# Gaps of 64, 128 and 256 bytes between SBUF tiles, in a cross-attention and feed-forward kernel on one core

## The chip, the cores and the metric

The kernel runs on one core of one Trainium2 chip. The metric is the device time of one execution in microseconds (us). Three runs of the kernel before gave 652.24, 652.51 and 652.98 us, with a median of 652.51 us. One more execution was profiled; it took 652.58 us.

## What is computed

`x` and `ctx_4096` are 8 batches of 128 rows by 512 channels. The kernel computes a cross-attention on the normalised `x` and adds it, and then a feed-forward layer with signed weights and routed channel scales, and adds that. Cut to what matters:

```python
def _L0_xattn_ref(latents, context, Wq, Wk, Wv, Wo):      # latents = layernorm(x)
    hidden_states = jnp.concatenate([context, latents], axis=1)
    q = (latents @ Wq).reshape(b, q_len, 4, 8, 128)       # 4 key heads, 8 query heads for each
    k = (hidden_states @ Wk).reshape(b, kv_len, 4, 128)
    v = (hidden_states @ Wv).reshape(b, kv_len, 4, 128)
    scores = jnp.einsum('bqhgd,bkhd->bhgqk', q, k) * scale
    attn = softmax(scores)
    out = jnp.einsum('bhgqk,bkhd->bqhgd', attn, v)
    return out.reshape(b, q_len, 4096) @ Wo

x = x + _L0_xattn_ref(_layernorm(x), ctx_4096, ...)
# ffn: out = xf * in_scale @ sign(weight).T * out_scale + bias, scales from a softmax over 8 experts
x = x + _L0_ffn_ref(_layernorm(x), ...)
```

## The kernel before

Every large operand is kept as a pair of float32r tiles, a high part (index HI) and a low part (index LO) that holds the rest, and each product is computed as three: high by high, and the two mixed ones. All products go into PSUM banks of 512 fp32 columns. A product reads two operands from SBUF. The stationary one (128 x 128) comes in through a weight load of its own, which the profile lists as PEld; the moving one (512 columns, or 256 in the scores) is streamed by the matmul itself, PE. TensorE loads the stationary operand of the next product while the current one streams.

The program has three parts. First come the projections of keys and values, and the first query heads (L1676 and L1620, up to about 124 us). Then follow 64 steps: 4 key heads, 2 quads of 4 query heads for each, and 8 batches in each quad. The eighth quad (from about 571 us) has steps of another form, since the feed-forward layer is woven into it. A tail of feed-forward work ends the program.

A step of the first seven quads stands on TensorE in this order (`step` in the TensorE block):

- `attend` (L1783): 6 products of 512 columns, attention weights times values. `vg` is stationary; `p_high` and then `p_low` move.
- `scores` for two heads (`product`, L1620): 6 products of 256 columns. `qT` is stationary, `kg` moves.
- `q_product` (L1744): 6 or 12 products of 512 columns for the queries of the next quad. `wq_ring` is stationary; `xT` moves in four kinds of these products and `x_sum`, a sum of parts of it, in the three others.
- `scores` for the two other heads: 6 products of 256 columns.
- `project_out` (L1818; in the eighth quad L1799 and L1803 too): 12 products of 512 columns, the output projection. `oT` is stationary, `wo_pair` moves.

Each block begins with waits on semaphores. The products inside it mostly have none. VectorE, ScalarE and GpSimd make the operands of later steps meanwhile, and SyncE issues the transfers.

Nothing schedules the program: its order is the order of the code. Tiles are placed in SBUF in the order in which `sb(...)` names them, each directly behind the last. The two stacks `pre` and `att` begin at the same place and share the space behind `gateT`, and `fin` shares it inside `att`. All slices that a product reads within a tile start at whole multiples of 512 bytes from the tile's start, so that the remainder of a distance by 512 depends on the two tiles alone.

Of the kernel before, what the change touches and what calls it, by code (L numbers as in the profile page):

```python
# [27 lines left out]
def xattn_ffn(nc, x, ct, wq, wk, wv, wo, ffn_wt, ffn_b, gate_t, cs, out):  # L28
# [6 lines left out]
    P = 128  # L35
# [22 lines left out]
    es = ExitStack()  # L58
    with es:
        def sb(stack, name, shape, dt=fp32):  # L60
            return stack.enter_context(nc.sbuf_tensor(name, shape, dt))
# [19 lines left out]
        acc = sb(es, "acc", [P, B, D])  # L81


        wq_ring = sb(es, "wq_ring", [P, 3, 2, 2, 2 * P], f32r)
        raw_a = sb(es, "raw_a", [P, HC, D])
        raw_b = sb(es, "raw_b", [P, QH, D])
# [29 lines left out]
        with ExitStack() as att:  # L116
            p_turned1 = sb(att, "p_turned1", [P, NB, QH, 32])
            with ExitStack() as fin:


                yf = sb(fin, "yf", [P, 2, D])
                yT = sb(fin, "yT", [P, 2, HC, T])
                z_pair = sb(fin, "z_pair", [P, 2, 2, HC, T], f32r)
                oscale = sb(fin, "oscale", [P, OS, D])

            x_sum = sb(att, "x_sum", [P, 3, 2, HC // 2, 512], f32r)
            q_tmp = sb(att, "q_tmp", [P, 2, 2, 512])
            qT = sb(att, "qT", [P, 2, QH, B * T], f32r)  # L130
            wo_pair = sb(att, "wo_pair", [P, 2, QH, D], f32r)

            kg = sb(att, "kg", [P, 2, 2, KEYS], f32r)
            vg = sb(att, "vg", [P, 2, 2, KC, P], f32r)
            prob = sb(att, "prob", [P, 2, 2, KEYS])
            p_turned0 = sb(att, "p_turned0", [P, NB, QH, 32])
            p_high = sb(att, "p_high", [P, QB, KC, QH * 32], f32r)
            r_all0 = sb(att, "r_all0", [P, P * QH])
            p_low = sb(att, "p_low", [P, 2, QB, KC, QH * 32], f32r)
            oT = sb(att, "oT", [P, 2, QH, T], f32r)  # L140
            gbias = sb(att, "gbias", [P, 1])
            gfac = sb(att, "gfac", [P, B])
            gsum = sb(att, "gsum", [P, 1])
            grec = sb(att, "grec", [P, 1])
            route3 = sb(att, "route3", [P, P])
            routeT = sb(att, "routeT", [P, T], f32r)
# [1903 lines left out]
```

## Time and profile before

| what | value |
|---|---|
| median of three runs | 652.51 us (652.24 to 652.98) |
| profiled execution, whole time | 652.58 us |
| its span, first to last instruction | 650.8 us |
| TensorE busy | 643.4 us, 99% of the span, 3243 products |
| weight loads busy | 540.8 us, 83% |
| VectorE, GpSimd, ScalarE busy | 481.7, 406.1, 372.1 us |

The profiled execution is 1.8 us longer than its span, and 0.07 us above the median of the runs. Products are pipelined, and their ends are modelled: a product of 512 columns counts as 390 ns of busy time while its successor starts about 228 ns after it. A busy share of 99% therefore says that products are always under way, and not that none of that time could be saved. What a product costs is read from the timeline: a row gives the start of a block and the number of its products, and the next row the start of the next block. The difference of the starts, divided by the number, is called the spacing here. The granted clock of TensorE is the higher of its two levels, 2.4 GHz, in this profile; at one column a clock, 512 columns take 213.3 ns and 256 take 106.7 ns.

### The profile page before, as it was taken

How to read it: one execution, taken by the hardware profiler on the slowest of the kernel's cores; microseconds unless marked ns; L12 is line 12 of the kernel's file. 1: busy time of each engine (PE TensorE's matmuls, PEld its weight loads, DVE VectorE, ACT ScalarE, POOL GpSimd, SP SyncE). 2: the span in 40 equal slices, each digit the busy share in tenths (PEclk: the TensorE clock that was granted, in tenths of full speed). 3: DMA queues.
4: the chain of work that ended last, by engine and by line, in shares of the span. 5: the costliest groups of instructions: out<-in, count | busy, mean ns of one | idle time of the engine just before them, and what ended most of it. 6: DMA issues, size and time to landing. Idle time of an engine off the chain costs nothing.

```text
span 650.8 us, 10949 instructions
## 1 busy us (share of the span) xinstructions
PE 643.4 (99%) x3243; PEld 540.8 (83%) x3243; DVE 481.7 (74%) x909; ACT 372.1 (57%) x917; POOL 406.1 (62%) x322
## 2 busy tenths in 40 slices
PE   8999999999999999999999999999999999999997
PEld 6888888888888888888888888888888888878876
DVE  5742233678887788778877887888788778988866
ACT  4443323765576557646755575567556755566643
POOL 5556673485595459545954585467546757894586
PEclk9999999999999999999999999999999999999999
DMA  8948546677878787777777777787778777776502
GB/s 276 372 181 294 220 186 218 227 275 252 272 260 279 245 283 268 265 254 274 266 258 259 265 268 275 260 275 255 255 267 278 267 273 262 265 258 230 210 29 88
DMA packets 97163, 162.10 MB, mean 249 GB/s; under 512 B 9168, under 2 KB 50384, under 8 KB 96080
## 3 DMA queue, kind: packets, MB, share of 16 engines
q1 hardware_dynamic: 96816, 161.00, 71.5%
q8 instruction: 27, 0.44, 0.3%
q10 hardware_dynamic: 288, 0.39, 0.2%
q14 instruction: 32, 0.26, 0.1%
HBM read 108.81 MB, written 52.56 MB: 248 GB/s over the span
## 4 chain that ended last, share of the span: by engine, by line
PE 94%; DMA 1%; DVE 1%; POOL 1%; issue 1%; ACT 1%; SPq 0%; ACTq 0%; DVEq 0%; POOLq 0%
PE bank L1818 24%; PE bank L1620 23%; PE bank L1744 20%; PE bank L1783 13%; PE bank L1676 6%; PE bank L1894 2%; PE bank L1653 1%; PE bank L1799 1%; PE bank L1843 1%; DMA p_low<-p_park 1%; POOL wo_pair L707 1%; PE bank L1630 1%; PE bank L1862 1%; PE bank L1835 0%; DMA raw_a<-in_Wv 0%
## 5 line engine op out<-in xcount | busy, mean ns | idle before, releaser
L671 POOL TENSOR_TENSOR p_low<-p_low,p_high 128x1024 fp32r<-128x1024 f32 x64 | 153.8, 2403 | 156.0 <-ACT p_high L824 155.9
L1818 PE MATMUL bank<-wo_pair,oT 128*128 128x512 f32 x720 | 175.9, 392 | 0.3 <-POOL wo_pair L707 0.3
L975 ACT ACTIVATE prob<-bank,nmax 128x256 f32<-128x256 f32 x256 | 118.9, 470 | 72.0 <-DVE nmax L1357 66.8
L1818 PEld LDWEIGHTS bank<-wo_pair,oT 128*128 128x128 f32 x720 | 131.0, 188 | 25.5 <-POOL wo_pair L707 1.1
L1620 PEld LDWEIGHTS bank<-kg,qT 128*128 128x128 f32 x768 | 108.0, 190 | 10.0 <-issue 0.2
L1357 DVE TENSOR_REDUCE nmax<-bank 128x2 f32<-128x512 f32 x128 | 87.3, 684 | 38.3 <-PE bank L1620 37.7
L1620 PE MATMUL bank<-kg,qT 128*128 128x256 f32 x768 | 111.4, 282 | 0.0
L1377 DVE STREAM_TRANSPOSE p_turned<-prob 128x512 f32<-128x512 f32 x128 | 90.2, 705 | 26.2 <-ACT prob L975 19.6
L824 ACT ACTIVATE oT<-bank 128x512 fp32r<-128x512 f32 x64 | 38.3, 598 | 111.9 <-DVE bank L1391 111.9
L1744 PE MATMUL bank<-xT,wq_ring 128*128 128x512 f32 x336 | 82.4, 391 | 0.0
L701 POOL TENSOR_TENSOR wq_ring<-raw_a,wq_ring 128x512 fp32r<-128x512 f32 x42 | 54.4, 1296 | 28.5 <-ACT wq_ring L824 28.5
L1744 PEld LDWEIGHTS bank<-xT,wq_ring 128*128 128x128 f32 x336 | 60.7, 188 | 10.7
L1783 PE MATMUL bank<-p_high,vg 128*128 128x512 f32 x256 | 68.7, 390 | 0.0
L824 ACT ACTIVATE p_high<-p_low 128x1024 fp32r<-128x1024 f32 x64 | 67.6, 1057 | 1.5 <-DMA p_low<-p_park 1.5
L1744 PE MATMUL bank<-x_sum,wq_ring 128*128 128x512 f32 x252 | 62.0, 395 | 0.0
L1783 PEld LDWEIGHTS bank<-p_high,vg 128*128 128x128 f32 x256 | 47.9, 188 | 9.8
L1744 PEld LDWEIGHTS bank<-x_sum,wq_ring 128*128 128x128 f32 x252 | 45.9, 188 | 9.4
L1180 DVE TENSOR_TENSOR stage<-bank,stage 128x512 fp32r<-128x512 f32 x32 | 21.8, 686 | 41.8 <-ACT stage L824 41.8
L975 ACT ACTIVATION_READ_ACCUMULATOR prob<-bank,nmax 128x1 f32 x256 | 50.4, 197 | 0.0
L1180 DVE TENSOR_TENSOR oT<-bank,oT 128x512 fp32r<-128x512 f32 x64 | 44.3, 692 | 2.3 <-ACT oT L824 1.4
L1384 DVE TENSOR_TENSOR acc<-bank,acc 128x512 f32<-128x512 f32 x64 | 43.1, 674 | 0.6 <-PE bank L1818 0.6
L824 ACT ACTIVATE stage<-bank 128x512 fp32r<-128x512 f32 x32 | 19.0, 598 | 42.9 <-PE bank L1620 29.7
(132 smaller groups left out, 960.0 us busy)
## 6 DMA issues: line engine op xcount, KB each, us to landing
p_park<-p_turned SPq DMA_DIRECT2D x64, 512.0 KB, 3.2
p_low<-p_park SPq DMA_DIRECT2D x64, 512.0 KB, 5.2
kg<-k_park SPq DMA_DIRECT2D x64, 256.0 KB, 2.9
vg<-v_park SPq DMA_DIRECT2D x64, 256.0 KB, 3.4
raw_a<-in_Wq SPq DMA_DIRECT2D x32, 256.0 KB, 4.8
v_park<-stage SPq DMA_DIRECT2D x8, 1024.0 KB, 4.5
raw_b<-in_Wo SPq DMA_DIRECT2D x32, 256.0 KB, 4.2
k_park<-stage SPq DMA_DIRECT2D x8, 1024.0 KB, 3.9
```

Source lines behind the costliest of these rows:

```text
L671: nc.gpsimd.tensor_tensor(part, part.bitcast(fp32), p_high[:, :].rearrange("p i c q -> p (i c q)"), ALU.subtract).then_inc(p_lo, 1)
L701: nc.gpsimd.tensor_tensor(slot[:, LO], q_left[u], slot[:, HI], ALU.subtract).then_inc(wq_lo, 1)
L824: return nc.scalar.activation(dst, src, ACT.Copy)
L975: ins = nc.scalar.activation(prob[:, p, j], s_bank[p][:, j * KEYS:(j + 1) * KEYS], ACT.Exp, bias=nmax[:, p, j:j + 1], accum_out=esum[:, t ...
L1180: return nc.vector.tensor_tensor(dst, a, b, ALU.subtract)
L1357: nc.vector.tensor_reduce(nmax[:, p], s_bank[p][:, :].rearrange("p (h k) -> p h k", h=2), AX.X, ALU.max, negate=True).then_inc(max_ready[p ...
L1377: nc.vector.transpose(turned_place(j)[:, :, 2 * p:2 * p + 2, :].rearrange("p k h q -> p h k q"), prob[:, p].rearrange("p h (k e) -> p h k ...
L1384: nc.vector.tensor_tensor(acc[:, t], wo_bank[:, :], acc[:, t], ALU.add).then_inc(acc_ready, 1)
L1620: last = nc.tensor.matmul(dst, left(a, c), right(b, c), start=(n == 0), stop=(n == 3 * chunks - 1))
L1744: last = nc.tensor.matmul((x_bank if piled else proj_bank)[h][:, :], left[:, a, c, h * P:(h + 1) * P], right[:, b, c, :], start=(n == 0), ...
L1783: last = nc.tensor.matmul(av_bank[:, :], vg[:, j % 2, vs, kc, :], ps[:, :, kc, :], start=(n == 0), stop=(n == 3 * KC - 1))
L1818: last = nc.tensor.matmul(wo_bank[:, :], oT[:, s, h, :], wo_pair[:, w, h, :], start=((s, w) == TERMS[0] and h == 0), stop=((s, w) == TERMS ...
```

## The change

Four tiles that nothing reads or writes are placed between the others. They push all later tiles to higher addresses: by 256 bytes behind `gap_wq`, by 384 behind `gap_keys`, by 448 behind `gap_p` and by 512 behind `gap_o`. The built program has the same instructions in the same order on every engine, with the same waits; the line numbers and the addresses are all that differs.

```diff
         acc = sb(es, "acc", [P, B, D])
+        sb(es, "gap_wq", [P, 64])
         wq_ring = sb(es, "wq_ring", [P, 3, 2, 2, 2 * P], f32r)
         raw_a = sb(es, "raw_a", [P, HC, D])
...
             wo_pair = sb(att, "wo_pair", [P, 2, QH, D], f32r)
+            sb(att, "gap_keys", [P, 32])
             kg = sb(att, "kg", [P, 2, 2, KEYS], f32r)
             vg = sb(att, "vg", [P, 2, 2, KC, P], f32r)
             prob = sb(att, "prob", [P, 2, 2, KEYS])
             p_turned0 = sb(att, "p_turned0", [P, NB, QH, 32])
+            sb(att, "gap_p", [P, 16])
             p_high = sb(att, "p_high", [P, QB, KC, QH * 32], f32r)
             r_all0 = sb(att, "r_all0", [P, P * QH])
             p_low = sb(att, "p_low", [P, 2, QB, KC, QH * 32], f32r)
+            sb(att, "gap_o", [P, 16])
             oT = sb(att, "oT", [P, 2, QH, T], f32r)
```

The starts of the tiles in a partition are in the built program. The distance is the start of the stationary tile less that of the moving one, and its remainder is taken by 512:

| products | stationary, moving | starts before | remainder before | remainder after |
|---|---|---|---|---|
| output projection, 768 | `oT`, `wo_pair` | 223072, 175968 | 0 | 256 |
| scores, 768 | `qT`, `kg` | 143200, 192352 | 0 | 384 (128 short of 512) |
| attention, 384 | `vg`, `p_high` or `p_low` | 196448, 208736 or 214880 | 0 | 448 (64 short of 512) |
| queries of the next quad, 336 | `wq_ring`, `xT` | 65664, 16512 | 0 | 256 |
| first queries, 72 | `wq_ring`, `xT` | 65664, 16512 | 0 | 256 |
| first queries, 24 | `wq_last`, `xT` | 106336, 16512 | 224 | 480 |
| queries of the next quad, 252 | `wq_ring`, `x_sum` | 65664, 110432 | 288 | 288 |
| keys of the context, 96 | `wk_pair`, `cT` | 175968, 143200 | 0 | 0 |
| keys of x, 96 | `wk_pair`, `xT` | 175968, 16512 | 224 | 480 |
| values of the context, 96 | `cT`, `wv_pair` | 143200, 110432 | 0 | 0 |
| values of x, 96 | `xT`, `wv_pair` | 16512, 110432 | 288 | 32 |
| feed-forward, 72 | `z_pair`, `wq_ring` | 118624, 65664 | 224 | 224 |

Every gap is a whole multiple of 64 bytes, so that no remainder by 64 changes.

## Rows read from the trace of the kernel before

**Rows 1.** The page: span, then busy time of each engine
```profile
span 650.8 us, 10949 instructions
PE 643.4 (99%) x3243; PEld 540.8 (83%) x3243; DVE 481.7 (74%) x909; ACT 372.1 (57%) x917; POOL 406.1 (62%) x322
```

**Rows 2.** The page: chain that ended last, by engine and by line
```profile
PE 94%; DMA 1%; DVE 1%; POOL 1%; issue 1%; ACT 1%; SPq 0%; ACTq 0%; DVEq 0%; POOLq 0%
PE bank L1818 24%; PE bank L1620 23%; PE bank L1744 20%; PE bank L1783 13%; PE bank L1676 6%; PE bank L1894 2%; PE bank L1653 1%; PE bank L1799 1%; PE bank L1843 1%; DMA p_low<-p_park 1%; POOL wo_pair L707 1%; PE bank L1630 1%; PE bank L1862 1%; PE bank L1835 0%; DMA raw_a<-in_Wv 0%
```

**Rows 3.** TensorE's waits: who waited, for whom, us, times, longest
```profile
PE bank L1799 <- ACT oT L824: 0.5, 1, 0.5
PE bank L1783 <- POOL p_low L671: 0.4, 1, 0.4
PE bank L1818 <- POOL wo_pair L707: 0.3, 1, 0.3
```

**Rows 4.** Timeline of TensorE, two steps with `xT` moving: start us, busy us, what
```profile
181.48 1.07 PE L1783 MATMUL bank<-p_high,vg 128*128 128x512 f32 x4
182.39 0.62 PE L1783 MATMUL bank<-p_low,vg 128*128 128x512 f32 x2
182.84 0.87 PE L1620 MATMUL bank<-kg,qT 128*128 128x256 f32 x6
183.56 1.54 PE L1744 MATMUL bank<-xT,wq_ring 128*128 128x512 f32 x6
184.93 0.88 PE L1620 MATMUL bank<-kg,qT 128*128 128x256 f32 x6
185.65 2.91 PE L1818 MATMUL bank<-wo_pair,oT 128*128 128x512 f32 x12
188.40 1.07 PE L1783 MATMUL bank<-p_high,vg 128*128 128x512 f32 x4
```

**Rows 5.** Timeline of TensorE, a step with `x_sum` moving
```profile
206.30 0.87 PE L1620 MATMUL bank<-kg,qT 128*128 128x256 f32 x6
207.01 2.95 PE L1744 MATMUL bank<-x_sum,wq_ring 128*128 128x512 f32 x12
209.81 0.87 PE L1620 MATMUL bank<-kg,qT 128*128 128x256 f32 x6
210.51 2.90 PE L1818 MATMUL bank<-wo_pair,oT 128*128 128x512 f32 x12
```

**Rows 6.** Timeline of TensorE, products of the keys and first queries
```profile
59.18 2.92 PE L1620 MATMUL bank<-cT,wk_pair 128*128 128x512 f32 x12
61.94 2.97 PE L1620 MATMUL bank<-xT,wk_pair 128*128 128x512 f32 x12
64.74 2.92 PE L1620 MATMUL bank<-cT,wk_pair 128*128 128x512 f32 x12
67.50 2.97 PE L1620 MATMUL bank<-xT,wk_pair 128*128 128x512 f32 x12
...
98.10 6.09 PE L1620 MATMUL bank<-xT,wq_ring 128*128 128x512 f32 x26
104.03 0.63 PE L1620 MATMUL bank<-xT,wq_last 128*128 128x512 f32 x2
```

**Rows 7.** Busy us (instructions) of each engine in 300 to 400 us, clock, DMA
```profile
300.00:400.00 100.00, 100.00 (x511) 85.33 (x510) 82.40 (x150) 63.34 (x165) 63.92 (x40) 1.00 0.78 268
```

**Rows 8.** Timeline of TensorE where the eighth quad begins
```profile
574.39 0.96 PE L1818 MATMUL bank<-wo_pair,oT 128*128 128x512 f32 x3
575.65 0.98 PE L1818 MATMUL bank<-wo_pair,oT 128*128 128x512 f32 x3 [0.30 <-POOL wo_pair L707]
576.47 1.09 PE L1783 MATMUL bank<-p_high,vg 128*128 128x512 f32 x4
578.00 0.73 PE L1783 MATMUL bank<-p_low,vg 128*128 128x512 f32 x2 [0.44 <-POOL p_low L671]
```

## The prediction

> **What bounds the kernel now.** I read the page's busy times first [rows 1], then the chain that ended last [rows 2], TensorE's waits [rows 3], and last the timeline of TensorE [rows 4 to 6]. The first says that TensorE always has a product under way, the second that 94% of the span is a chain of its products, and the third that its waits for other engines inside the steps come to about a microsecond in all. So neither another engine nor a transfer sets the time: the distance from one product's start to the next one's does. A change that moves only addresses can act only there, or not at all.
>
> The spacings of the timeline are the numbers that the rest stands on. A row's start is taken from the next row's start and divided by the count.
>
> - Output projection: 185.65 to 188.40 for 12 products, 229.2 ns each [rows 4].
> - Queries with `xT`: 183.56 to 184.93 for 6, 228.3 ns [rows 4]. First queries: 98.10 to 104.03 for 26, 228.1 ns [rows 6].
> - Attention: 181.48 to 182.84 for 4 and 2, 226.7 ns; the last two of these alone, 182.39 to 182.84, 225.0 ns [rows 4].
> - Scores: 120.0 ns in both blocks of rows 4, and 118.3 and 116.7 ns in those of rows 5; the mean of the four is 118.8 ns.
> - Queries with `x_sum`: 207.01 to 209.81 for 12, 233.3 ns [rows 5].
> - Keys: 230.0 ns with `cT` moving and 233.3 ns with `xT`, in turn [rows 6].
>
> The 512 columns alone need 213.3 ns at the granted clock of 1.00 [rows 7], and 256 need 106.7 ns. Every product thus pays 10 to 20 ns more than its columns.
>
> **Does the distance matter at all?** Two pairs of rows say so. The queries with `xT` and with `x_sum` are the same line and the same shape, with the same stationary tile, and differ by 5.0 ns [rows 4, 5]; the keys with `cT` and with `xT` have the same stationary tile and differ by 3.3 ns [rows 6]. In both pairs the slower kind is the one whose two tiles lie 32 bytes off a multiple of 64 apart (remainders 288 and 224), and the faster one has a remainder of 0. The scores show in addition that the surcharge isn't fixed: one shape, one pair of tiles, 116.7 to 120.0 ns [rows 4, 5]. So part of the surcharge is something that can shrink, and it depends on where the operands lie. Against this, the key blocks with `cT` at 59.18 and at 64.74 read slices that lie 512 and 2048 bytes apart from each other's and take 2.76 us both [rows 6]: shifts by whole multiples of 512 change nothing. Remainders of 64, 128 or 256 do not occur in any of these blocks. What they do is the open question of this case.
>
> The Trainium skill has a rule that speaks against the whole change: TensorE has two independent SBUF read ports, one for the moving operand and one for the weight load, so that loading the next weights takes nothing from the running matmul (TensorE: Matmul & The Clock Gate, in Step-by-step: what each phase is for). By that rule the distance is without effect and the sum of this change would be zero. The trace does not agree with it as far as an offset of 32 bytes goes, where products are 3.3 to 5.0 ns longer; for offsets of whole multiples of 64 no run here shows anything yet.
>
> **The change part by part.** No instruction is added, removed or moved on any engine, SyncE's transfers and queues included, and no wait is added. The four gaps cost no time by themselves. What can change is the surcharge of the kinds whose remainder changes. How much there is to win or lose:
>
> - Output projection, 768 products, surcharge 229.2 - 213.3 = 15.9 ns: 12.2 us.
> - Scores, 768 products, 118.8 - 106.7 = 12.1 ns: 9.3 us.
> - Attention, 384 products, 226.7 - 213.3 = 13.4 ns: 5.1 us.
> - Queries with `xT`, 336 products, 15.0 ns: 5.0 us; first queries, 72 products, 14.8 ns: 1.1 us.
>
> Together 32.7 us: the gain if the surcharge vanished, which is the lower bound. The upper bound is the nearest row of a bad distance, the 233.3 ns of `x_sum` [rows 5]. If all of these kinds went there, the output projection would lose 4.1 ns x 768 = 3.1 us, the attention 6.6 ns x 384 = 2.5 us, the queries 5.0 ns x 336 = 1.7 us and the first ones 0.4 us; for the scores, which have no row at such a distance, I take the largest of these steps, 6.6 ns x 768 = 5.1 us. Together 12.8 us.
>
> Between a gain of 32.7 and a loss of 12.8 us I take the state that each shape already reaches in its best block, since such a block shows what the surcharge falls to when the two streams happen to lie well to each other: 116.7 ns for 256 columns [rows 5] and 225.0 ns for 512 [rows 4]. That is 2.1 ns x 768 = 1.6 us in the scores, 4.2 ns x 768 = 3.2 us in the output projection, 1.7 ns x 384 = 0.7 us in the attention, 3.3 ns x 336 = 1.1 us and 3.1 ns x 72 = 0.2 us in the queries: 6.8 us. The weakest figure in it is the 225.0 ns, a difference of two rounded starts over two products.
>
> The kinds with `xT` in the keys, in the values and with `wq_last` go from 224 to 480 and from 288 to 32, 216 products in all. They stay 32 bytes off a multiple of 64, so I cost them at nothing; a step of 3.3 ns either way, the one that separates the key blocks, would be 0.7 us, inside the range. Products with `x_sum`, with `cT`, and the feed-forward ones keep their remainder and cost nothing more or less. VectorE, ScalarE and GpSimd read and write at addresses with the same remainder by 64 as before, and have slack: in 100 us of steps they are busy for 82.4, 63.3 and 63.9 us [rows 7]. That is the cover for anything the addresses do to them, and it would take 17.6 us more in each 100 for VectorE to become the bound.
>
> A faster TensorE gets the gain only where it isn't already waiting. Where the eighth quad begins it waits 0.30 us for GpSimd's low parts of `wo_pair`, 0.44 us for its `p_low`, and 0.5 us for ScalarE's `oT` [rows 3, 8]; what the products of those 15 us save is added to the waits. That is 15 of 650 us, or about 2% of the gain, 0.1 to 0.2 us. Next late, if the gain is a small one, is TensorE itself again.
>
> The sum against the profiled execution: 652.58 - 6.8 + 0.2 = 646.0 us. The median of the runs lies 0.07 us below that execution, which changes nothing: **646 us**.
>
> **The rivals.**
>
> *Nothing happens, 652.5 us.* The interference may repeat every 64 bytes. Every gap is a multiple of 64, so every product would meet exactly the situation that it met before. For it: the only offset that the rows show to cost anything is one of 32, the shifts by 512 change nothing, and all remainders by 64 stay. Against it: nothing but that the rows cannot show any other multiple of 64. This is also where the time ends by the skill's rule of independent ports. The price is 0, from 652.0 to 653.0 us.
>
> *Slower, 659 us.* A remainder of 0 may be the good place. The rows with 32 bytes to either side of it (288 is 256 and 32, 224 is 256 less 32) are both worse, and the two streams, which start together with each product, may stay in step at 0 and fall out of it at 64, 128 or 256. The place is every block of L1818, L1783, L1744 with `xT` and the scores of L1620. At half of the way to the spacing of `x_sum` it costs 12.8 / 2 = 6.4 us, 659.0 us; at all of the way 665.4 us. It decides when the spacing of the output projection rises above 229.2 ns and that of the scores above 118.8 without another kind's fall to pay for it: 2 ns more over the 2328 products concerned are 4.7 us.
>
> *Much faster, 631 us.* The surcharge may be collisions of two streams of one place in memory, and a distance that keeps them apart would end most of them. With two thirds of 32.7 us gone, less 2% for the waits, the time would be 652.6 - 21.4 = 631.2 us. For it: the surcharge varies in one shape. Against it: no block of the trace, whatever stands before it, gets below 10.0 ns, the scores' best [rows 5]; a part may be the fixed price of going from one product to the next. On that price the Trainium skill says, of back-to-back bf16 products, that a start-to-start distance is N divided by 2.4 GHz and about 2.5 ns (TensorE: Matmul & The Clock Gate, Wait — 56ns, not 53.3ns?). By that figure of the Trainium skill, an estimate of the part that can be won is 2328 x 2.5 ns = 5.8 us less than the pot above.
>
> **How the numbers follow.** Forecast, a small gain: 0.33. Much faster: 0.10. Nothing: 0.30. Slower: 0.27. The distances differ from kind to kind, so a mixture is likely, in which some kinds gain and others lose; that draws all cases towards the middle, and the sign is nearly open. The likeliest case has its own range, 641 to 651 us. The range over all cases goes from 634 us, which leaves out the better half of the large gain, to 659 us, the half-way point of the loss. Faster by over 0.2% (about 1.3 us, what a measurement of this kernel can tell from no change) takes the forecast and the large gain, 0.43; within 0.2%, 0.30; slower, 0.27.
>
> **What would show each step right or wrong.** In the profile after, the spacings by kind. The forecast wants about 225 ns in the output projection and in the queries with `xT`, 225 in the attention and 117 in the scores, with `x_sum` still at 233 and the keys with `cT` at 230. "Nothing" wants every block of rows 4 to 6 unchanged to 0.01 us. The loss wants 231 ns and above in blocks of L1818 or 121 and more in the scores. If the spacings fall but the span doesn't, the waits of rows 3 have grown. The prediction is wrong if kinds that keep their remainder move by as much as those that change it: then it isn't the distance that matters but something else in the addresses, such as the place of each tile for itself.

## The result, and the profile after

The changed kernel takes 654.55 us (median of 6 runs, 654.23 to 655.42) against 652.66 us for the kernel before in the same measurement (652.24 to 654.09). The ratio is 1.0031, with a 95% interval from 1.0019 to 1.0042: slower by 0.3%, about 1.9 us, where a gain of 6.5 us was forecast.

The span grew from 650.8 us to 652.7 us, and the page hardly shows where. Busy time by engine:

```profile
span 652.7 us, 10949 instructions
...
PE 645.8 (99%) x3243; PEld 541.1 (83%) x3243; DVE 481.7 (74%) x909; ACT 372.6 (57%) x917; POOL 406.3 (62%) x322
```

TensorE's waits for others are what they were [rows 3]: who waited, for whom, us, times, longest.

```profile
PE bank L1788 <- POOL p_low L676: 0.4, 1, 0.4
PE bank L1804 <- ACT oT L829: 0.4, 1, 0.4
PE bank L1823 <- POOL wo_pair L712: 0.3, 1, 0.3
```

VectorE, ScalarE and GpSimd kept their slack, as the window that answers to [rows 7] shows. Behind the length of the window stand the busy times of TensorE's products, its weight loads, VectorE, ScalarE and GpSimd, then the granted clock, the busy share of the DMA engines and what they moved in GB/s:

```profile
300.00:400.00 100.00, 100.00 (x509) 84.88 (x508) 82.34 (x149) 62.19 (x160) 64.91 (x40) 1.00 0.79 267
```

So the time is in the spacing of the products. This is the timeline of TensorE after, the step that answers to [rows 4]; all line numbers are five higher:

```profile
181.93 1.09 PE L1788 MATMUL bank<-p_high,vg 128*128 128x512 f32 x4
182.86 0.62 PE L1788 MATMUL bank<-p_low,vg 128*128 128x512 f32 x2
183.32 0.88 PE L1625 MATMUL bank<-kg,qT 128*128 128x256 f32 x6
184.03 1.54 PE L1749 MATMUL bank<-xT,wq_ring 128*128 128x512 f32 x6
185.42 0.87 PE L1625 MATMUL bank<-kg,qT 128*128 128x256 f32 x6
186.12 2.92 PE L1823 MATMUL bank<-wo_pair,oT 128*128 128x512 f32 x12
188.88 1.09 PE L1788 MATMUL bank<-p_high,vg 128*128 128x512 f32 x4
```

From start to start: the attention takes 183.32 - 181.93 = 1.39 us where it took 1.36, the two blocks of scores 0.71 and 0.70 us where both took 0.72, the queries 1.39 us where they took 1.37, and the output projection 2.76 us where it took 2.75. A block's starts are rounded to 0.01 us, so that a difference of 0.01 says little by itself. The spacings of the whole trace are firmer, with products left out behind which TensorE waited. Times their number they give, in us more than before: `p_high` products 1.41, `p_low` products 0.47, queries with `xT` 0.20, output projection 0.20, `x_sum` 0.02, keys 0.00, scores -0.48. Together these are 1.8 us, and the span grew by 1.9. Not all else stayed: the block of keys that began at 59.18 [rows 6] begins at 59.44, and waits further on gave back a part of that. These 0.26 us lie within the scatter of the start: the first block of keys begins anywhere from 53.3 to 54.0 us in three kernels with the spacings of the kernel before (e6, e10 and e11 below). The keys themselves go as before, to 0.01 us a block:

```profile
59.44 2.92 PE L1625 MATMUL bank<-cT,wk_pair 128*128 128x512 f32 x12
62.19 2.97 PE L1625 MATMUL bank<-xT,wk_pair 128*128 128x512 f32 x12
65.00 2.92 PE L1625 MATMUL bank<-cT,wk_pair 128*128 128x512 f32 x12
67.75 2.97 PE L1625 MATMUL bank<-xT,wk_pair 128*128 128x512 f32 x12
```

Of the four kinds whose distance the change set, then, one is clearly worse (attention, remainder 448), one a little better (scores, 384), and two, with 768 and 408 products, are almost where they were although they moved by 256.

### The profile page after: what moved, and what is told of

It reads as the page before. It is cut to its first block, busy times and chain, and to the rows that moved or that the text cites. A ratio compares the mean times of both kernels' runs of the same rounds, so it can differ in the third digit from the quotient of the medians.

```text
span 652.7 us, 10949 instructions
## 1 busy us (share of the span) xinstructions
PE 645.8 (99%) x3243; PEld 541.1 (83%) x3243; DVE 481.7 (74%) x909; ACT 372.6 (57%) x917; POOL 406.3 (62%) x322
## 4 chain that ended last, share of the span: by engine, by line
PE 97%; DMA 1%; DVE 1%; issue 1%; ACT 0%; DVEq 0%; ACTq 0%; SPq 0%
PE bank L1823 25%; PE bank L1625 24%; PE bank L1749 21%; PE bank L1788 13%; PE bank L1681 6%; PE bank L1899 2%; PE bank L1658 1%; PE bank L1804 1%; PE bank L1848 1%; DMA p_low<-p_park 1%; PE bank L1635 1%; PE bank L1867 1%; PE bank L1642 1%; PE bank L1840 0%; DMA p_park<-p_turned 0%
## 5 line engine op out<-in xcount | busy, mean ns | idle before, releaser
L1788 PE MATMUL bank<-p_high,vg 128*128 128x512 f32 x256 | 70.2, 396 | 0.0
```

The source lines that it names most:

```text
L1788: last = nc.tensor.matmul(av_bank[:, :], vg[:, j % 2, vs, kc, :], ps[:, :, kc, :], start=(n == 0), stop=(n == 3 * KC - 1))
```

## The experiments

Each kernel is the kernel before with other gaps. Twelve were measured, each beside the kernel before, whose median was between 652.61 and 652.77 us in these measurements. The ratios are taken within a measurement, and differences in us too, except where two changed kernels are compared. The table gives the remainder of the distance by 512 for each kind and, behind it, the mean spacing in ns over the whole trace, with products left out behind which TensorE waited. "Out" is the output projection and "x_sum" the queries with `x_sum`; in "attention" the spacing is that of the products with `p_high`.

| kernel | out | queries with xT | scores | attention | x_sum | time, ratio to before (95%) |
|---|---|---|---|---|---|---|
| before | 0: 228.9 | 0: 228.7 | 0: 118.8 | 0: 227.2 | 288: 232.6 | 652.66 |
| after | 256: 229.1 | 256: 229.2 | 384: 118.1 | 448: 232.8 | 288: 232.7 | 654.55, 1.0031 (1.0019 to 1.0042) |
| e1 | 0: 229.1 | 0: 229.9 | 0: 118.8 | 448: 233.4 | 288: 234.0 | 655.71, 1.0044 (1.0031 to 1.0058) |
| e2 | 256: 229.2 | 256: 229.3 | 384: 119.4 | 0: 228.2 | 288: 232.7 | 653.96, 1.0025 (1.0014 to 1.0035) |
| e3 | 192: 229.6 | 64: 233.3 | 448: 117.7 | 384: 231.8 | 288: 232.9 | 656.54, a single run |
| e4 | 64: 232.8 | 128: 232.8 | 320: 116.6 | 320: 231.8 | 288: 232.8 | 657.34, a single run |
| e5 | 0: 229.1 | 0: 229.3 | 0: 118.8 | 0: 227.0 | 256: 228.9 | 651.12, 0.9973 (0.9963 to 0.9983) |
| e6 | 0: 228.9 | 256: 228.6 | 256: 118.8 | 256: 227.2 | 32: 232.6 | 652.90, 1.0003 (0.9994 to 1.0012) |
| e7 | 0: 229.1 | 0: 229.3 | 384: 119.4 | 0: 228.2 | 288: 232.7 | 654.42, 1.0028 (1.0018 to 1.0037) |
| e8 | 256: 227.0 | 0: 228.6 | 320: 117.7 | 0: 230.0 | 256: 228.5 | 648.90, 0.9942 (0.9929 to 0.9955) |
| e9 | 256: 229.8 | 0: 229.0 | 448: 116.0 | 0: 231.6 | 256: 228.8 | 650.40, 0.9964 (0.9949 to 0.9978) |
| e10 | 256: 228.9 | 256: 228.6 | 0: 118.8 | 0: 227.2 | 288: 232.6 | 652.66, 0.9999 (0.9990 to 1.0009) |
| e11 | 0: 228.9 | 0: 228.7 | 0: 118.8 | 0: 227.2 | 288: 232.6 | 652.91, 1.0003 (0.9994 to 1.0013) |
| e12 | 256: 230.8 | 0: 230.3 | 352: 118.4 | 0: 230.8 | 256: 230.8 | 654.04, 1.0015 (1.0003 to 1.0028) |

The profiled execution of e7 (656.74 us) is the slowest of its ten. From 590 to 594 us its granted clock was 0.57, so partly at the lower level, after TensorE had been busy for only 2.05 of the 3 us before. The products spaced at 427 ns there are left out of its means.

The diffs below leave out the lines around a gap and name the tile ahead of which it stands.

### Is the loss the attention's? (e1, e2)

```diff
 e1: ahead of p_high
+            sb(att, "gap_p", [P, 16])
 e1: ahead of oT
+            sb(att, "gap_o", [P, 112])
```

> Against the kernel before, only the attention's remainder moves (0 to 448); the output projection is brought back to 0 by a gap of 448 bytes ahead of oT, and the scores and the queries stay at 0. Theory A (the loss is the attention's own: in the changed kernel its six products take about 1.40 us instead of 1.36): its 64 blocks cost 1.8 to 2.0 us, so about 2.0 us more than before, 654.6 us, and the scores back at 0.72 us a block instead of 0.70 to 0.71 add nothing. Theory B (the loss comes from the absolute places of the tiles or from the sum of all gaps, not from the distance of one kind): the attention blocks are not all 0.03 us longer, or other kinds move too, and the time is anywhere between 652.5 and 656.

```diff
 e2: the changed kernel, but ahead of p_high no gap, and ahead of oT
-            sb(att, "gap_o", [P, 16])
+            sb(att, "gap_o", [P, 32])
```

> The changed kernel with the attention alone brought back: the 64 bytes ahead of p_high are moved to the gap ahead of oT, so that the attention has remainder 0, and scores (384), output projection (256) and queries (256) stay as in the changed kernel. Theory A: the attention blocks are at 1.36 us again, the scores keep their gain of about 0.6 us in all, and the time is 652.1 us, 0.1% below the kernel before and 2.5 below the changed one. Theory B: it stays near the changed kernel, 654 us or more.

Measured: 655.71 us, 3.1 above before, where theory A had 2.0; and 653.96 us, where theory A had 652.1. The timeline of the kernel with the attention alone moved shows its blocks at 1.39 us, as in the changed kernel:

```profile
405.66 1.10 PE L1785 MATMUL bank<-p_high,vg 128*128 128x512 f32 x4
406.59 0.62 PE L1785 MATMUL bank<-p_low,vg 128*128 128x512 f32 x2
407.05 0.88 PE L1622 MATMUL bank<-kg,qT 128*128 128x256 f32 x6
```

407.05 - 405.66 = 1.39 us. That part of theory A holds: moving this one distance costs the attention 1.7 us in spacings. But it costs others as well. The queries, whose distance is 0 here as before, go from 228.7 to 229.9 ns, and those with `x_sum` from 232.6 to 234.0, 0.5 and 0.35 us in all. And with the attention back at 0, the loss that is left (1.35 us) is spread over kinds that should not have moved, the attention among them: `p_high` 228.2 instead of 227.2 ns and `p_low` 229.9 instead of 227.1. Theory B, the absolute places, was not excluded by this pair. So the first theory was incomplete: a kind's spacing depends on its own distance and on something in the blocks around it.

### What remainders do what? (e3, e4, e6)

```diff
 e3: ahead of wq_ring
+        sb(es, "gap_wq", [P, 16])
 e3: ahead of kg
+            sb(att, "gap_keys", [P, 16])
 e3: ahead of p_high
+            sb(att, "gap_p", [P, 32])
```

> A look at other remainders, read kind by kind from the timeline: queries with xT 64, output projection 192, scores 448 (64 short of 512), attention 384 (128 short). Theory P64 (only the remainder by 64 counts for operands in one piece; the attention is different because its moving operand lies in four pieces): the queries stay at 228 ns and the output projection at 229 ns. Theory P256 (the remainder by 256 counts for all kinds, which is why 256 changed nothing): both rise towards the 233 ns of x_sum, 1.3 us in the queries and 3 us in the output projection, and the time is 655 us or more. In both the attention at 384 is open: 226.7 if it repeats every 128 bytes, above 230 if every 256.

```diff
 e4: ahead of wq_ring
+        sb(es, "gap_wq", [P, 32])
 e4: ahead of kg
+            sb(att, "gap_keys", [P, 48])
 e4: ahead of p_high
+            sb(att, "gap_p", [P, 48])
 e4: ahead of oT
+            sb(att, "gap_o", [P, 48])
```

> A third set: queries with xT 128, output projection 64, scores 320 (192 short of 512), attention 320. Theory P64: queries 228 ns, output projection 229 ns. Theory P256: both above 231 ns, and the time 655 us or more. The scores, which took 120 to 116 ns a product at remainders 0 and 384, should differ from both in theory P256 and be one of the two in a theory of 128 bytes.

The queries went to 233.3 ns at 64 and 232.8 ns at 128, the output projection to 232.8 ns at 64, and the attention to 231.8 at 384 as at 320. The 229.6 ns of the output projection at 192 is the one that theory P256 had too high. The timeline of the kernel with the output projection at 64:

```profile
403.95 2.95 PE L1822 MATMUL bank<-wo_pair,oT 128*128 128x512 f32 x12
406.74 1.09 PE L1787 MATMUL bank<-p_high,vg 128*128 128x512 f32 x4
407.67 0.62 PE L1787 MATMUL bank<-p_low,vg 128*128 128x512 f32 x2
408.13 0.86 PE L1624 MATMUL bank<-kg,qT 128*128 128x256 f32 x6
```

Twelve products take 406.74 - 403.95 = 2.79 us, 232.5 ns each, just as `x_sum` did [rows 5]. This ends the theory that only the remainder by 64 counts. That 128 is bad and 256 isn't ends one of 128 as well. The scores went the other way: 116.6 ns on average at 320, and inside many of these blocks the records show them 113 to 114 ns apart, where in the kernel before the usual distance inside a block is 120 ns.

Whether it is the remainder by 256, for all kinds at once:

```diff
 e6: ahead of wq_ring, and again behind gateT, where wq_last and p_turned1 begin
+        sb(es, "gap_wq", [P, 64])
+        sb(es, "gap_pre", [P, 64])
 e6: ahead of kg, and again ahead of p_high
+            sb(att, "gap_keys", [P, 64])
+            sb(att, "gap_p", [P, 64])
```

> Queries with xT, scores and attention each at a remainder of 256 by 512, the output projection at 0, with all remainders by 256 as in the kernel before, across the kinds too. Theory P256: every kind keeps its spacing to 0.3 ns, and the time is 652.6 us, within 0.1%. Theory P512, or absolute places count: the kinds move as they did in the changed kernel, and the time is 653.5 us or more.

Every spacing of the table stayed within 0.1 ns, that of `x_sum` (from 288 to 32) too, and the ratio is 1.0003. The distance counts by its remainder by 256 bytes, for operands in one piece and for the attention's `p_high`, which a product reads in four.

### Which parts of the change do the harm? (e7, e10, e11)

```diff
 e7: ahead of kg
+            sb(att, "gap_keys", [P, 32])
 e7: ahead of oT
+            sb(att, "gap_o", [P, 96])
```

> Only the scores' remainder moves, from 0 to 384; attention, output projection and queries stay at 0. With attention back but scores, queries and output projection as changed, the time was 1.35 us above the kernel before. Theory C (the scores at 384 leave TensorE's two streams out of step, and the blocks behind them pay for it): the scores' own spacing changes by under 1 ns, the queries, the attention and the output projection are 0.2 to 1 ns slower each, and the time is 653.5 to 654 us. Theory D (the loss of that kernel came from the queries and the output projection at 256): the time is 652.1 to 652.6 us here.

```diff
 e10: ahead of wq_ring
+        sb(es, "gap_wq", [P, 64])
 e10: ahead of oT
+            sb(att, "gap_o", [P, 64])
```

> The changed kernel with both the scores and the attention back at 0: only the queries and the output projection are at 256. Theory P256: these two parts of the change do nothing, 652.6 us within 0.2%, every kind at its spacing of before. Rival: part of the loss is theirs (the output projection behind scores at 0 is 0.2 ns slower a product), 653.2 us or more.

The two parts with 256 alone cost nothing: 652.66 us against 652.65, ratio 0.9999. The scores alone cost 1.7 us (1.0028), and the spacings of that kernel are those of the one with the attention back (e2) to 0.1 ns. Theory C is right in its direction and theory D is out. This is the answer to what e2 left open: the gaps of 256 are harmless, and its loss came with the scores' gap.

A part of it sits in the last product of a block. In the kernel before, the second product with `p_low` begins at 182.39 + 0.23 = 182.62 us [rows 4], and with it the weight loads of the scores behind it, those of `qT`:

```profile
182.62 0.89 PEld L1620 LDWEIGHTS bank<-kg,qT 128*128 128x128 f32 x6
```

The tiles that are read together there are the moving one of this block and the stationary one of the next, and their distance is a third one that the gaps set. From `p_low` to `qT` it is 0 by 256 in the kernel before, 128 in e7 (and in e2) and 64 in the changed kernel, and the last product with `p_low` takes 226.7, 232.5 and 235.8 ns (means over the steps from 150 to 570 us, as are the next). From `wo_pair` to `vg` it is 0 before and 128 in e7, and the last product of an output projection takes 226.7 and 232.5 ns. From `xT` to `qT` it is 224 before and 0 in e5, and the last product of the queries takes 235.0 and 226.6 ns. So some of the kinds that "should not have moved" in e2 had a distance that did. No run moved such a distance alone.

This is the timeline of the kernel with the scores alone moved:

```profile
405.91 0.62 PE L1785 MATMUL bank<-p_low,vg 128*128 128x512 f32 x2
406.37 0.89 PE L1622 MATMUL bank<-kg,qT 128*128 128x256 f32 x6
407.10 2.96 PE L1746 MATMUL bank<-x_sum,wq_ring 128*128 128x512 f32 x12
409.89 0.87 PE L1622 MATMUL bank<-kg,qT 128*128 128x256 f32 x6
410.60 2.89 PE L1820 MATMUL bank<-wo_pair,oT 128*128 128x512 f32 x12
```

In e7 the scores behind the attention take 407.10 - 406.37 = 0.73 us. In the changed kernel, with the same remainder of 384 but an attention at 448 ahead of them, they take 0.71 us (184.03 - 183.32 above), and over the whole trace scores take 119.4 ns a product here and 118.1 ns there. One distance, two costs, by what stands ahead. The difference is all behind the attention (means of 121.2 and 118.6 ns); behind queries with `xT` the scores take 117.4 ns in both kernels. So the parts do not add up: the attention alone costs 3.1 us and the scores alone 1.7 us, and both together, with the harmless gaps of 256, 1.9 us.

```diff
 e11: ahead of xT, the first tile
+        sb(es, "gap_all", [P, 16])
```

> The kernel before with one gap of 64 bytes ahead of xT, the first tile: every tile moves by 64, and no distance changes. Theory P256 (only the distance of the two operands counts): 652.6 us within 0.2%, each kind at its spacing of before. Rival G (the place of each tile for itself counts, or its alignment to 128 or 256 bytes): the kinds move by more than 0.5 ns a product, and the time by more than 1.3 us.

A shift of everything by 64 bytes leaves every spacing in the table as it was, ratio 1.0003. Rival G is out, and with it what was left of theory B: it is the distance between tiles that counts, not their places.

### Can it be used? (e5, e8, e9, e12)

```diff
 e5: behind gateT, where wq_last and p_turned1 begin
+        sb(es, "gap_pre", [P, 8])
```

> One gap of 32 bytes behind gateT, and no other: all tiles that a product reads then start at the same remainder by 256, so that x_sum, the keys and values of x, and the feed-forward products go from 32 or 224 to 0, and so does the distance across each change from one kind of product to the next. Theory P256 (what counts is the remainder by 256, 0 is the good one, and a kind that ends out of step costs the next kind its first products): x_sum falls from 232.6 to about 227 ns (252 products, 1.4 us), keys and values of x from 233.5 to 227 ns (192 products, 1.2 us), the first products of the output projection and of the keys of the context lose their slow start (1.5 us and 0.3 us), the scores settle at 120 ns (0.9 us more): about 649 us. Theory P512 (the remainder by 512 counts): x_sum, at 256, stays near 229 to 233 ns and the time is 650 to 652 us.

Measured 651.12 us, ratio 0.9973 (0.9963 to 0.9983): faster than both kernels, though by 1.7 us instead of the 3.7 expected. The keys did exactly what was expected, in both kinds 2.72 us for 12 products, 226.7 ns (the timeline of this kernel):

```profile
58.93 2.88 PE L1621 MATMUL bank<-cT,wk_pair 128*128 128x512 f32 x12
61.65 2.88 PE L1621 MATMUL bank<-xT,wk_pair 128*128 128x512 f32 x12
64.37 2.88 PE L1621 MATMUL bank<-cT,wk_pair 128*128 128x512 f32 x12
```

Beside the keys the other engines do as much as before: from 59 to 75 us VectorE and ScalarE are busy for 4.2 and 4.5 us in both kernels. The output projection did not lose its slow start. The timeline of one of its blocks, taken in two windows, first the begin of the block and then its seventh product and the end:

```profile
408.07 1.32 PE L1819 MATMUL bank<-wo_pair,oT 128*128 128x512 f32 x5
...
409.46 1.52 PE L1819 MATMUL bank<-wo_pair,oT 128*128 128x512 f32 x6
410.82 0.39 PE L1784 MATMUL bank<-p_high,vg 128*128 128x512 f32 x1
```

The first six products take 409.46 - 408.07 = 1.39 us, 231.7 ns each, and the last six 410.82 - 409.46 = 1.36 us, 226.7 ns each. In step is used here for products 226.7 ns apart, out of step for other spacings. A block of 512 columns that comes behind scores starts out of step and settles after about five products; now `x_sum` (228.9 ns, not the 227 expected) starts in this way too. With a distance of 0 a block settles at 226.7 ns; at 64 the output projection was at 232.5 ns over its whole block.

```diff
 e8: e5, and ahead of kg
+            sb(att, "gap_keys", [P, 48])
 e8: ahead of oT
+            sb(att, "gap_o", [P, 16])
```

> The kernel with the one gap of 32 bytes behind gateT (all remainders by 256 at 0), and the scores alone moved to 64 by 256 (320 by 512), attention 0 and output projection 256. In the third set the scores fell to 113 to 114 ns a product inside a block at this remainder. Theory E (each kind has its own remainder at which it settles low: 64 for the 256 columns of the scores, 0 for the 512 columns of the others): scores at 115 to 116 ns instead of 118.8, 2 to 3 us less in all, the other kinds within 1 ns of before, and the time is 648 to 649.5 us. Rival F (a block hands its phase on, and what the scores gain the blocks behind them lose, as with the scores at 384): no less than 651 us.

648.90 us, ratio 0.9942 (0.9929 to 0.9955): the fastest kernel of the study, 3.8 us below the kernel before and 5.7 below the changed one. The time is as theory E had it, and the way there is not. Against e5 the scores fell only to 117.7 ns, worth 0.9 us, not to 115 or 116; the output projection fell from 229.1 to 227.0 ns, 1.6 us, which was not expected; and the attention rose to 230.0 ns, 0.8 us. The same two windows, of this kernel:

```profile
406.64 1.52 PE L1821 MATMUL bank<-wo_pair,oT 128*128 128x512 f32 x6
...
408.00 1.52 PE L1821 MATMUL bank<-wo_pair,oT 128*128 128x512 f32 x6
409.36 0.39 PE L1786 MATMUL bank<-p_high,vg 128*128 128x512 f32 x1
```

1.36 us for each half: behind scores with this distance the output projection is in step from its first product. The queries, which stand behind scores as well, are not: their first three products take 239, 232 and 231 ns. More of the gain over e5 lies in how the output projection starts than in the scores themselves.

```diff
 e9: as e8, but ahead of kg and of oT
+            sb(att, "gap_keys", [P, 16])
+            sb(att, "gap_o", [P, 48])
```

> The same with the scores at 192 by 256 (448 by 512). In the second set the scores took 117.7 ns there. Theory E: 117.5 ns, 1 us less than with all at 0, about 650 us. Rival F: 651 us or more, since the attention and the output projection start out of step.

```diff
 e12: as e8, but ahead of kg and of oT
+            sb(att, "gap_keys", [P, 40])
+            sb(att, "gap_o", [P, 24])
```

> All remainders by 256 at 0 but the scores' at 96. The scores' spacing has been 118.8 ns at 0, 117.7 at 64, 119.4 at 128, 116.0 at 192 with all other kinds at 0. Theory H (kinds hand their phase on, and the total is no smooth function of one remainder): anything between 648 and 652 us, with the scores between 116 and 119 ns, and the output projection either in step from its first product (227.0 ns, as with the scores at 64) or not (229 ns). Rival, the smooth one: between the neighbours 64 and 128, scores 118 to 119 ns, output projection 228 ns, 650 to 651 us.

With the scores at 192 by 256 they have their lowest mean, 116.0 ns, below the 117.5 expected; of the 2.1 us that this gains against the kernel before, 1.2 us go back in the attention (231.6 ns) and 0.7 in the output projection (229.8 ns), and the time is 650.40 us. Here, too, what stands ahead counts: behind the attention all six products of a block of scores take 113.3 ns, the lowest of the study, and behind queries they take 118.3. At 96, between 64 and 128, the time is 654.04 us: the scores are at 118.4 ns, as the smooth rival had them, but the output projection (230.8 ns) and the queries with `xT` (230.3 ns) are slower than with the scores at 64 (e8) or at 128 (e7), and the time lies above the range of both theories. The total isn't a smooth function of one remainder.

## Why the prediction was wrong

- **What bounds the kernel, and that only the spacing can move:** right. Instructions, waits and the other engines' busy time stayed, and the loss is in the spacings (1.8 us).
- **That the distance matters, from the pairs of rows with a remainder of 32:** right, and now tried by itself: the gap of 32 bytes (e5) took the keys with `xT` from 233.6 to 226.7 ns. The sign that would have spoken against it stayed away: in the changed kernel no kind that keeps its distance moved by more than 0.1 ns.
- **"I take the state that each shape already reaches in its best block":** this is the step that failed, and it failed by its sign. It was a value chosen between two ends that came from rows, but no row said that a new distance draws a kind towards its best block. The terms, as predicted and as the trace has them: output projection -3.2 us, +0.2; scores -1.6, -0.5; attention -0.7, +1.9; first and later queries with `xT` -1.3, +0.2. The scores alone went the forecast way. The best block of 512 columns was moreover misread: the 225.0 ns were 0.45 us between rounded starts over two products, as the prediction feared, and the trace has 226.7 ns there. At that spacing stood nearly all products of the attention already, so its term could not be a gain, and those of the other products of 512 columns were too large. The rows that were at hand, with shifts by 512 free and offsets of 32 to either side both worse, spoke for 0 as a good place, and the prediction said so only in its rival.
- **The pot of 32.7 us:** mostly not to be had in this way. At none of the distances tried do 512 columns settle below the 226.7 ns that they have at 0, so that 13.4 ns a product stayed in every kernel. The scores alone have better distances than 0. What the 13.4 ns are is open. The estimate from the Trainium skill's 2.5 ns for bf16 products (TensorE: Matmul & The Clock Gate, Wait — 56ns, not 53.3ns?) is far from what any run here settled at with these float32r operands.
- **The rival "nothing happens":** right for the two kinds that moved by 256 (e10: ratio 0.9999), though for another reason than the one given. It isn't the remainder by 64 that is kept but that by 256.
- **The rival "slower":** it came true, and its reason held for the attention: 0 is the good place, and a distance of 448 (192 by 256) puts its products out of step. Its price (6.4 us and more) and its place were wrong, since it took all kinds to leave the good place while two of them landed on it again. The point at which it was to decide, the output projection above 229.2 ns and the scores above 118.8, was never reached; the attention decided.
- **The kinds with `xT` in keys and values costed at nothing:** right. The keys take 233.6 ns before and after, the values 233.6 and 233.3 ns.
- **That a kind's cost is its own:** taken for granted in every term, and wrong. The scores at 384 are 0.5 us slower than before when they are moved alone (119.4 ns, with 1.7 us more in the whole time), and 0.5 us faster beside the moved attention (118.1 ns).
- **The rule that speaks against the change:** the Trainium skill's statement that the load of the next weights takes no SBUF read bandwidth from the running matmul (TensorE: Matmul & The Clock Gate, Step-by-step: what each phase is for) was read as leaving all of these kernels at one time. They differ by 6.8 us between e8 and e1 with the same instructions, so the measurement decides against that reading. That it is the weight load and the moving operand that meet is an inference from the fact that the distance between exactly these two tiles counts; no run took the load away. Nor did one keep the other engines from SBUF. Against a part of theirs speaks that the attention of the kernel before stays at 226.7 ns in all its positions through steps in which VectorE is busy for 82.4 of 100 us [rows 7].

## What to carry to other kernels

Where TensorE's products follow each other without a gap and both operands are 32-bit, compare the spacing of one shape over different tiles: if it differs, print the distances of the tiles' starts by 256 bytes, also from the moving tile of a block to the stationary one of the next, and first bring products of 512 columns to 0, which here was one gap of 32 bytes and 0.3%. Then try the shorter products at other multiples of 64, and judge by the whole time, because a block hands its state on to the next. Don't choose distances by kind from the surcharge alone: that there is something to win says nothing of which way it lies.

## What was not expected of the hardware

- The spacing depends on the distance of the two operands by 256 bytes: shifts by 256 in three kinds at once changed no spacing by more than 0.1 ns (e6), nor did a common shift by 64 (e11).
- Products of 512 columns settle at 226.7 ns at 0, and take 232.8 ns at 64 (output projection) and at 128 (queries), 233.3 ns at 64 (queries) and 229.6 ns at 192 (output projection); for 256 columns 0 is among the worse ones (118.8 ns against 116.0 to 117.7 at 64 and 192).
- After a change from 256 to 512 columns about five products pass until the spacing has settled (231.7 ns for the first six, 226.7 for the rest in e5), except in the output projection with the scores at 64 by 256 (226.7 from the first in e8). Out of step can also be handed on between blocks of 512 columns: the keys with `cT`, at a distance of 0, take 229.6 ns in turn with keys at 224, and 226.7 ns in turn with keys at 0 (e5).
- The last product of a block goes by the distance from its moving tile to the stationary tile of the next block: 226.6 to 226.7 ns at 0, 232.5 at 128, 235.0 at 224 (before, e5, e7).
- Two disturbances can cancel in part: 3.1 and 1.7 us alone, 1.9 us together.
